# Transfers and Gram blocks of the first stream, and buffers of the output stage, in an eight-core AdaLN, attention and mixture-of-experts layer

### What does this kernel compute?

```python
mod = (silu(c) @ wmod).reshape(16, 6, 1, -1)       # sa, ca, ga, sb, cb, gb
ga, gb = (sign * max(|.|, 0.25) of each)
h = layernorm(x) * (1 + ca) + sa
q, k, v = h @ Wq, h @ Wk, h @ Wv                   # 16 heads of 64
energy = einsum('nahd,nbhd->nab', q, k)            # heads a, b; summed over the positions h
att = softmax(energy / 8, axis=2)
x = x + ga * (einsum('nab,nbsd->nasd', att, v).reshape(N, S, HID) @ Wo + bo)
h = layernorm(x) * (1 + cb) + sb
p = softmax(max(h @ gate_W + gate_b, 1e-4))        # 8 experts, two kept per token
w = max(p, 0.1) over its sum for the two kept
x = x + gb * sum_e w_e * (h @ expert_W[e] + expert_b[e]) / 2
```

### What does the change do?

In the first stream the load of Wq is issued when fourteen tiles have been modulated (six before); the row 2 of the modulation weights is loaded after the turn of the second sequence's second tile; the small constants follow row 3; the zero rows of the two outputs come from another zero region, after the last tile of the second stream. G_B of the first sequence is taken with G_A, tile by tile, and its three parts are copied out a little after G_A's. In both layer norms epsilon is the bias of the square root and has no operation of its own.

In the output stage there are four `xo` and three `h2b` for the first 24 tiles (three and two after), the further ones in the home of expert 3. Expert 3 is therefore loaded late, behind the first seven gathers, and expert 5 early, right behind expert 4 (before, 3 was loaded behind 2, and 5 behind the gathers). The routing scratch of the first sequence moves to the home of expert 3 too.

```diff
-ST, FC = 4, 2
-X1 = 5
+ST, FC = 3, 2
+X1 = 4
...
-NXO = 3
-XO = [i % NXO for i in range(NU)]
+NXO, NH2 = 4, 3
+LENT = 24
+XO = [i % NXO for i in range(LENT)] + [i % (NXO - 1) for i in range(NU - LENT)]
+H2 = [i % NH2 for i in range(LENT)] + [i % (NH2 - 1) for i in range(NU - LENT)]
+def uses(table, b, end):
+    return sum(x == b for x in table[:end])
+def before(table, i):
+    return max((m for m in range(i) if table[m] == table[i]), default=None)
...
+    xo += [at(f"xo{NXO - 1}", [128, HID], F32, 3 * W16 + 8192)]
+    h2b += [at(f"h2b{NH2 - 1}", [128, HID], BF16, 3 * W16 + 12288)]
...
-    RTS = [Routing(0, 5 * W16), Routing(1, WO_AT)]
+    RTS = [Routing(0, 3 * W16), Routing(1, WO_AT)]
...  # TensorE, gram_first and gram_rest
             m = gram(u, BANK_A, G_A)
+            if n == 0:
+                m = gram(u, BANK_B, G_B)
...
-            for u in us:
-                gram(u, BANK_B, G_B)
+            if n:
+                for u in us:
+                    gram(u, BANK_B, G_B)
...  # VectorE, ln_stats and out_tile
-            v.wait_ge(v_st, ST * i + 3)
-            v.tensor_scalar_add(c[:, 13:14], c[:, 13:14], EPS_LN).then_inc(v_st, 1)
...
-            v.wait_ge(v_x1, b + 4)
-            v.tensor_scalar_add(c[:, 13:14], c[:, 13:14], EPS_LN).then_inc(v_x1, 1)
...  # ScalarE
-            s.activation(c[:, 14:15], c[:, 13:14], AF.Sqrt).then_inc(s_ln, 1)
+            s.activation(c[:, 14:15], c[:, 13:14], AF.Sqrt, bias=epsc).then_inc(s_ln, 1)
...
-            if i >= 2:
-                s.wait_ge(t_T2, i - 1)
-                s.wait_ge(d_h2w[i % 2], 16 * (i // 2))
+            if before(H2, i) is not None:
+                s.wait_ge(t_T2, before(H2, i) + 1)
+                s.wait_ge(d_h2w[H2[i]], 16 * uses(H2, H2[i], i))
...
                 for j in range(NT, NT + NXB - 1):
+                    if j == NT + NXB - 2:
+                        gram_out(OUT_B[:3])
                     ln_norm(j)
...  # GpSimd
-        g.wait_ge(v_ln, LN * 6)
+        g.wait_ge(v_ln, LN * 14)
         g.dma_start(WQ, wview(dwq)).then_inc(d_wq, 16)
+        g.wait_ge(t_T, NT + 2)
+        mod_row(2, WMB[0], d_wmj)
+        g.wait_ge(t_row2, 2)
+        mod_row(3, WMB[0], d_wmj)
         g.dma_start(trib, dtri).then_inc(d_cst2, 16)
...
-        g.wait_ge(t_ga, 1)
-        mod_row(2, WMB[0], d_wmj)
-        g.wait_ge(t_row2, 2)
-        mod_row(3, WMB[0], d_wmj)
...
         load_expert(2)
-        load_expert(3)
         g.wait_ge(t_o, NT)
...
         load_expert(4)
+        g.wait_ge(t_v, V_HALF0)
+        load_expert(5)
         for i in range(LEAD):
             gather(i)
-        load_expert(5)
+        g.wait_ge(d_x1w[NXO - 1], 16 * uses(XO, NXO - 1, NU))
+        g.wait_ge(d_h2w[NH2 - 1], 16 * uses(H2, NH2 - 1, NU))
+        g.wait_ge(s_h2, LENT)
+        g.wait_ge(t_T2, LENT)
+        load_expert(3)
...  # SyncE
         for i in range(NXB, NU):
             ln_load(i)
-            if i == NT - 3:
-                y.wait_ge(v_one, 3)
-                for n in range(N_SEQ):
-                    y.dma_start(dout[n][0:TRASH, :], zero).then_inc(d_z, 16)
-                    y.dma_start(h2scr[n][0:TRASH, :], zerob).then_inc(d_z, 16)
+        zeros()
...
         for i in range(NU):
             x1_store(i)
-            if i and i + 2 < NU:
-                out_load(i + 2)
+            while loaded < NU and (before(XO, loaded) or 0) < i:
+                out_load(loaded)
+                loaded += 1
             if i:
                 h2_store(i - 1)
```

More of the change, by code:

```diff
@@ L65 @@
 NXB = 4
-NXO = 3
-XO = [i % NXO for i in range(NU)]
-XON = [i // NXO + 1 for i in range(NU)]
+NXO, NH2 = 4, 3
[6 more added lines that the diff above has]
+    return max((m for m in range(i) if table[m] == table[i]), default=None)
 VALUES = [(0, v % 8, v // 8, None) for v in range(NT)]
@@ L176, in build_program @@
     RE = WO_AT + W16
-    xo = [at(f"xo{i}", [128, HID], F32, RE + 4096 * i) for i in range(NXO)]
-    h2b = [at(f"h2b{i}", [128, HID], BF16, RE + 12288 + 2048 * i) for i in range(2)]
+    xo = [at(f"xo{i}", [128, HID], F32, RE + 4096 * i) for i in range(NXO - 1)]
+    xo += [at(f"xo{NXO - 1}", [128, HID], F32, 3 * W16 + 8192)]
+    h2b = [at(f"h2b{i}", [128, HID], BF16, RE + 12288 + 2048 * i) for i in range(NH2 - 1)]
+    h2b += [at(f"h2b{NH2 - 1}", [128, HID], BF16, 3 * W16 + 12288)]
     h2T = at("h2T", [128, NCHUNK, 128], BF16, RE + 16384)
@@ L193, in build_program @@
     nid = at("nid", [128, HID], BF16, RE + 20480)
-    zero = at("zero", [128, HID], F32, WO_AT)
-    zerob = at("zerob", [128, HID], BF16, WO_AT + 4096)
     top = RE + 18432
@@ L227, in build_program @@
     ffst = lnst[0:2]
+    epsc = place_at("epsc", [128, 1], F32)
     bd8 = place_at("bd8", [128, 128], BF16)
@@ L255, in __init__ @@
             self.Q2 = own("rQQ", [128, 2, NT, NEXP])
+            self.T = own("rT", [128, NEXP, NT])
+            self.I = own("rI", [128, NEXP, NT])
+            assert self.off == off + 4096
+            self.off = off
+            self.rhs = [own(f"rrhs{i}_", [128, 4, 5, NJ], BF16) for i in range(2)]
+            self.off = off + 4096
+            self.je = own("rje", [128, NJ, NEXP])
+            self.off = off + 4096
+            self.oh = [own(f"roh{i}_", [128, 4, 128], BF16) for i in range(2)]
             self.wk = own("wpick", [128, 2 * NT])
@@ L259, in __init__ @@
             self.j = own("sj", [128, 2 * NT])
-            self.T = own("rT", [128, NEXP, NT])
-            self.I = own("rI", [128, NEXP, NT])
             self.e = own("re", [128, 4 * NEXP])
             self.E = own("rE", [128, NJ])
-            self.je = own("rje", [128, NJ, NEXP])
             self.val = own("rval", [128, 2 * NT, 5], BF16)
             self.iota = own("riota", [128, 128], BF16)
-            self.oh = [own(f"roh{i}_", [128, 4, 128], BF16) for i in range(2)]
-            self.rhs = [own(f"rrhs{i}_", [128, 4, 5, NJ], BF16) for i in range(2)]
             self.oj = [own(f"roj{i}_", [128, 4, NJ], BF16) for i in range(2)]
-            assert self.off <= off + W16
-    RTS = [Routing(0, 5 * W16), Routing(1, WO_AT)]
+            assert self.off <= off + W16 // 2
+    RTS = [Routing(0, 3 * W16), Routing(1, WO_AT)]
     psA = nc.alloc_psum_tensor("psA", [128, 1024], F32).ap()
@@ L325, in build_program @@
     d_x1w = [sem(f"d_x1w{i}") for i in range(NXO)]
-    d_h2w = [sem(f"d_h2w{i}") for i in range(2)]
+    d_h2w = [sem(f"d_h2w{i}") for i in range(NH2)]
     d_ex = [sem(f"d_ex{e}") for e in range(NEXP)]
@@ L520, in gram_rest @@
             us = range(4 * c, 4 * c + 4)
[L521 to L524, removed]
-            for u in us:
-                gram(u, BANK_B, G_B)
+            if n and c == 0:
+                t.wait_ge(s_t, 2 * NCHUNK)
+                t.wait_ge(v_mid, 1)
+            if n:
+                for u in us:
+                    gram(u, BANK_B, G_B)
             if c == 0:
@@ L665, in turn2 @@
                 m = t.transpose(psT[:, 128 * k:128 * k + 128],
-                                h2b[i % 2][:, 128 * k:128 * k + 128], id128[:])
+                                h2b[H2[i]][:, 128 * k:128 * k + 128], id128[:])
             m.then_inc(t_T2, 1)
@@ L984, in out_tile @@
             v.wait_ge(t_o, i + 1)
-            v.wait_ge(d_xo[XO[i]], 16 * XON[i])
+            v.wait_ge(d_xo[XO[i]], 16 * uses(XO, XO[i], i + 1))
             v.tensor_add(x, x, psAB[i % 2]).then_inc(v_x1, 1)
@@ L1046, in weigh @@
             if n == 0:
-                v.wait_ge(t_v, V_HALF0)
+                v.wait_ge(t_v, NT)
             else:
@@ L1190, in combine @@
                 v.wait_ge(d_y[ORDER[i - NYS][0]], 16 * NTH[i - NYS])
-            elif 1 <= i <= NXO:
-                v.wait_ge(d_x1w[i - 1], 16 * XO.count(i - 1))
+            elif 1 <= i < NXO:
+                v.wait_ge(d_x1w[i - 1], 16 * uses(XO, i - 1, NU))
             elif i == 4:
-                for k in range(2):
-                    v.wait_ge(d_h2w[k], 16 * NT)
+                for k in range(NH2 - 1):
+                    v.wait_ge(d_h2w[k], 16 * uses(H2, k, NU))
             elif i == 5:
@@ L1199, in combine @@
                                    gb2[n], ALU.mult, ALU.mult).then_inc(v_y, 1)
+        v.memset(epsc, EPS_LN).then_inc(v_one, 1)
         v.memset(onesb, 1.0).then_inc(v_one, 1)
-        v.memset(zero, 0.0).then_inc(v_one, 1)
-        v.memset(zerob, 0.0).then_inc(v_one, 1)
         v.memset(nid, 0.0).then_inc(v_nid, 1)
@@ L1288, in ln_std @@
             c = lnst[i % NXB]
+            if i == 0:
+                s.wait_ge(v_one, 1)
             s.wait_ge(v_st, ST * i + ST)
-            s.activation(c[:, 14:15], c[:, 13:14], AF.Sqrt).then_inc(s_ln, 1)
+            s.activation(c[:, 14:15], c[:, 13:14], AF.Sqrt, bias=epsc).then_inc(s_ln, 1)
         def ln_norm(i):
@@ L1312, in gram_first_out @@
             s.wait_ge(t_ga, n + 1)
-            if n == 0:
-                s.wait_ge(d_z, 64)
-            else:
+            if n:
                 s.wait_ge(t_t, 2 * NCHUNK)
@@ L1321, in gram_rest_out @@
```

(48 more changed lines are left out.)

### Where does the old version spend its time?

The page is one execution under the profiler, slowest core; times in us unless marked ns, Lnnn a source line. Parts: engine busy times, 40 slices in busy tenths (PEclk is TensorE's granted clock), DMA queues, the critical chain, the costliest instruction groups (busy, mean ns, idle before and its releaser), DMA issues.

```text
span 1001.5 us, 16989 instructions; the slowest of 8 cores (981.0 to 1001.5 us)
## 1 busy us (share of the span) xinstructions
PE 841.3 (84%) x5200; PEld 409.2 (41%) x5200; DVE 429.5 (43%) x908; ACT 509.0 (51%) x1055; POOL 220.3 (22%) x183
## 2 busy tenths in 40 slices
PE   2563678898999898999969836979998999998983
PEld 0231344455544443444424423534444444443441
DVE  4374646521213634555589536722232222322321
ACT  4253536632335634555544424446666566665651
POOL 0010000000000000000000300255555656555452
PEclk9878789999999998999979956979999999999997
DMA  8799373188576399666835999579898989998897
GB/s 253 253 189 236 89 168 116 43 149 138 93 111 129 56 186 266 211 210 160 241 133 162 261 222 169 77 150 179 163 188 155 187 156 183 167 183 158 165 165 119
DMA packets 58779, 166.28 MB, mean 166 GB/s; under 512 B 7668, under 2 KB 7684, under 8 KB 58696
## 3 DMA queue, kind: packets, MB, share of 16 engines
q0 software_dynamic: 35616, 95.14, 56.7%
q1 hardware_dynamic: 23080, 70.06, 21.4%
HBM read 131.32 MB, written 67.64 MB: 199 GB/s over the span
## 4 chain that ended last, share of the span: by engine, by line
DMA 40%; PE 31%; DVE 11%; issue 10%; ACT 5%; SPq 2%; POOL 1%; DVEq 0%; POOLq 0%; ACTq 0%
DMA out<-ysb,idx 26%; PE psC L568 6%; DMA h2scr<-h2b 4%; DMA xb<-x 4%; PE psA L632 3%; PE psB L632 3%; PE psA L650 2%; PE psC L632 2%; DMA WM<-wmod 2%; DMA out<-xo 2%; PE psB L749 2%; PE psB L650 2%; DVE lnst L901 2%; SPq L1573 2%; PE psA L749 2%
## 5 line engine op out<-in xcount | busy, mean ns | idle before, releaser
L1473 POOL DMA_INDIRECT out<-ysb,idx x78 | 124.5, 1597 | 192.5 <-DMA out<-ysb,idx 118.3
L1438 ACT ACTIVATE hgT<-psC,shift,scale 128x128 bf16<-128x128 bf16 x312 | 113.0, 469 | 81.3 <-PE psC L729 81.3
L749 PE MATMUL psB<-EXP,hgT 128*128 x624 | 147.1, 391 | 2.7 <-ACT hgT L1438 2.4
L749 PE MATMUL psA<-EXP,hgT 128*128 x624 | 147.0, 390 | 2.0 <-ACT hgT L1438 1.7
L1438 ACT ACTIVATE hgT<-psT,shift,scale 128x128 bf16<-128x128 bf16 x312 | 113.0, 469 | 66.5 <-PE psT L729 66.5
L1198 DVE SCALAR_TENSOR_TENSOR ysb<-psB,wsl,gb 128x1024 f32<-128x1024 f32 x39 | 50.1, 1284 | 129.0 <-PE psB L755 109.6
L1198 DVE SCALAR_TENSOR_TENSOR ysb<-psA,wsl,gb 128x1024 f32<-128x1024 f32 x39 | 50.1, 1284 | 120.9 <-PE psA L755 104.3
L1459 POOL DMA_INDIRECT hg<-h2scr,idx x78 | 76.9, 986 | 110.2 <-issue 109.7
L1372 ACT ACTIVATE h2b<-xo,lnst 128x1024 bf16<-128x1024 f32 x32 | 39.7, 1241 | 119.9 <-DVE lnst L1005 77.7
L749 PEld LDWEIGHTS psB<-EXP,hgT 128*128 128x128 bf16 x624 | 61.1, 100 | 72.3 <-issue 11.2
L749 PEld LDWEIGHTS psA<-EXP,hgT 128*128 128x128 bf16 x624 | 61.0, 100 | 71.8 <-issue 11.2
(11 more groups left out here) (230 smaller groups left out, 1171.2 us busy)
## 6 DMA issues: line engine op xcount, KB each, us to landing
xb<-x SPq DMA_DIRECT2D x32, 512.0 KB, 7.6
xo<-x SPq DMA_DIRECT2D x32, 512.0 KB, 5.2
EXP<-expw POOLq DMA_DIRECT2D x8, 2048.0 KB, 30.6
out<-xo SPq DMA_DIRECT2D x32, 512.0 KB, 4.5
WM<-wmod SPq DMA_DIRECT2D x16, 512.0 KB, 18.9
h2scr<-h2b SPq DMA_DIRECT2D x32, 256.0 KB, 5.6
WMB<-wmod POOLq DMA_DIRECT2D x2, 2048.0 KB, 22.0
WM<-wmod POOLq DMA_DIRECT2D x2, 2048.0 KB, 23.4
```

Of the source, the lines that this page charges most:

```text
L749: t.matmul(halves(y)[h], hgT[i % 3][:, k, :], pieces[w][0], start=(k == 0), stop=False)
L1438: m = s.activation(hgT[i % 3][:, k, :], psH[i % 2][:, 128 * k:128 * k + 128], AF.Identity, bias=shift[:, k, n:n + 1], scale=scale[:, k, n: ...
L1473: g.indirect_dma_start(dout[n], bass.IndirectOffsetOnAxis(idx[n][:, j:j + 1], 0), ysb[i % NYS], None, compute_op=ALU.add).then_inc(d_y[n], 16)
```

### How long did it take before?

| | before |
|---|---|
| time, median of 3 (lowest to highest) | 1008.67 us (999.97 to 1013.47) |
| the profiled execution: its own time; span in the profile | 1003.04 us; 1001.5 us |
| spans of the eight cores | 981.0 to 1001.5 us |
| busy, share of the span: PE; DVE; ACT; POOL | 84%; 43%; 51%; 22% |
| the chain that ended last, by engine | DMA 40%, PE 31%, DVE 11%, issue 10%, ACT 5% |
| of it, by line | DMA out<-ysb 26%, h2scr<-h2b 4%, xb<-x 4%, WM<-wmod 2%, out<-xo 2% |
| issue to landing, median | xb<-x 7.6 us, xo<-x 5.2 us, WQ<-wq 26.8 us, EXP<-expw 30.6 us, h2scr<-h2b 5.6 us |

### Did it help?

The kernel now needs 3.1% less time.

| | before | changed |
|---|---|---|
| time, median (lowest to highest) | 1008.67 us (999.97 to 1015.87, 5 runs) | 973.32 us (971.01 to 1020.17, 5 runs) |
| changed over before | 1 | 0.9685, 95% interval 0.9619 to 0.9752 |
| the profiled execution: its own time; span | 1003.04 us; 1001.5 us | 1020.17 us; 1018.6 us |
| issue to landing, median: xb<-x; EXP<-expw; h2scr<-h2b | 7.6; 30.6; 5.6 us | 5.3; 27.7; 4.6 us |

The changed kernel is faster by 3.15%. In some executions of any of these kernels some cores show a lower granted clock and end later: ratios leave these executions out, and where a profiled one is of this kind (the changed kernel's, in which cores 2 and 3 end at 1009.4 and 1018.6 us and the others at 960.9 to 970.1, and that of the run with the buffers alone put back) the stages concerned are read from the other six cores.

What follows compares the result with a forecast made beforehand. The prediction saw the first stream held by waits for tiles, the second by TensorE, and the output stage largely by TensorE. Terms 14 + 1 + 5 + 6 + 3 - 2 = 27 us took 1008.7 to 982 us, between 964 and 1000.

Steps and rivals of the forecast that it cites:

- first stream: transfers moved: First stream, 45 to 139 us: moving Wq's load and others later wins 14 of VectorE's 22 us wait for tiles.
- first stream: epsilon add: VectorE chain of the first stream: dropping one small operation is worth at most 2 us over sixteen tiles, counted 1.
- second stream: Gram blocks moved: Three bank B blocks, 6.9 us of TensorE, leave a stretch where it is busy 83.7 of 95 us; counted 5.
- output stage: buffers, experts' loads: Further buffers and one expert load less at the start give 6 us before 480 us, and 3 us after.
- output stage: epsilon add: Output stage's layer norm: the prediction named no gain there; its epsilon term covered only sixteen tiles.
- zero rows in their new place: Behind the stream, beside Wvt and mod row 3: the zero rows take 2 us back.
- the 6 us counted for the stage's first half: Output stage before 480 us: buffers and one expert load less should give 6 of TensorE's 9.4 us free.
- two experts' loads follow each other: Output stage: experts 4 and 5 back to back hold loads and stores; with Wq's delay, 1017 us; over 2% slower 0.04.

### Why the time fell, and where the forecast was off

The forecast was 982 us, between 964 and 1000; it is 973. Its sum was 27 us; at the end of the output stage the changed kernel is 27.7 us ahead, and by the ratio of the times it gains 3.15%, about 32 us of 1008. The 4 us between lie in no stage that the rows separate: the profiled execution of the kernel before took 1003.04 us, and its times go from 999.97 to 1015.87. The terms of the sum were not as counted:

| term, us | counted | measured |
|---|---|---|
| first stream: transfers moved | 14 | 11.2 with the epsilon add still in place, 15.1 without it |
| first stream: epsilon add | 1 | 5.4 with the transfers moved, 1.5 without |
| second stream: Gram blocks moved | 5 | 0.6 to 2.3 |
| output stage: buffers, experts' loads | 9 | 6.2 |
| output stage: epsilon add | 0 | 2.1 |
| zero rows in their new place | -2 | 0 |

The sum came out close because the misses cancel: the Gram blocks and the output stage's buffers and loads gave less than counted, the epsilon add gave more, and the zero rows in their new place cost nothing. That is luck, and that the 14 lies near what the transfers gave is in part luck too: it was counted of 22.0 us that VectorE waits for tiles from 45 to 139 us, but the first stream ends at 120, and only 13.6 of the 22.0 lie in it.

**The main cause is the first stream's transfers.** In the kernel before, Wq (2 MB as stored) and the zero rows (1.5 MB of writes) were in flight between 70 and 97 us beside the stream's tiles. The DMA engines were busy 92% of the stretch from 45 to 103 us, and a tile of x came after 18.3 us. With the first stream's transfers put back into the changed kernel, and nothing else, the first copy out of the Gram banks, which marks the end of that stream, goes from 103.6 to 118.7 us, of 120.2 in the kernel before, and VectorE's wait for tiles in that stream from 3.3 to 17.9 us (13.6 before; all waits on core 3). The forecast had this mechanism.

What it put down to Wq's load is only in part Wq's doing. With Wq alone put back the first copy came 6.2 us later, with the zero rows alone 3.3, with all transfers 15.1. (The four small constants, 180 KB that load right behind Wq in that last run, were not separated; row 2 of the modulation weights was issued only at 119.6 us there and has no part in it.) Alone, Wq's delay is nearly given back (1.7 us at the end of the second stream), as the forecast said of the move: Wq meets the first tiles of the second stream now, where VectorE's wait is 9.7 us, and 5.7 with Wq alone put back. The zero rows moved to a place where no cost of theirs shows: they land in about 5 us there, against 14.6 and 17.3 before, and from the first Gram copy to the last it is 111.2 us with them and 112.5 with the zero rows alone put back. The 2 us counted for them did not come. The Trainium skill, "Trainium Kernel Development and Optimization", section Key Constraints, says that DMAs issued from different engines run on the same 16 DMA engines and interleave. The trace agrees: Wq is issued by GpSimd and the tiles of x by SyncE, and with Wq alone put back the first stream's wait for tiles rose from 3.3 to 9.2 us.

**The step that failed is the epsilon add** of the layer norm, taken as one small operation, "worth 2 us over sixteen tiles at most", and counted as 1; for the output stage it was not counted at all. Its busy time, 0.15 us, would give 2.4 us over sixteen tiles. But the add needs the aggregate just before it, and starts 0.31 us behind the start of it, where the reciprocal of an earlier tile, which does not need it, starts after 0.12. A tile falls from 3.60 to 3.28 us, and with the add put back alone the first copy comes 5.4 us later and the output stage takes 2.1 us more: 7.5 us in all, and some 8 by the ratios to the kernel before, 0.9764 and 0.9685, whose intervals overlap. The Trainium skill, "VectorE: DVE Perf Modes", section "The DRAIN you can't avoid", gives a test of eight copies in which a semaphore after each cost nothing extra. Here the add and its wait went together, so no run separates them, but the two took 0.32 us a tile, twice the add's busy time; for this chain the measurement decides.

This gain also hangs on the other. With all transfers put back but no epsilon add, the first copy comes at 118.7 us, 1.5 before the kernel with both: while the tiles come late, VectorE's shorter chain ends in a longer wait, 17.9 us for tiles in the first stream against 13.6. With the transfers where they were, the bound of 2 us would have held in the first stream.

**The Gram blocks** of the set G_B, moved into the first stream, were counted by what leaves TensorE in the second, 6.9 us, and 5 of it as gain. TensorE did become less busy in the second stream (92.95 us of 111, and 99.18 with the blocks put back), but it waits 6.2 us more there for ScalarE's copies. A busy share of 83.7 in 95 us had been read as a bound by TensorE; with the blocks put back alone the second stream ends 2.3 us later than in the changed kernel, and 0.6 later than in another run whose streams are the changed kernel's, no more.

**The output stage** went from 243.1 to 234.4 us, close to the 9 that were counted, for other reasons in part: the further buffers and the exchange of two experts' loads give 6.2, the epsilon add 2.1. The exchange (expert 3 no longer loaded at the stage's start) brings the eighth tile 6.5 us forward by itself; the buffers add nothing up to the sixteenth tile, and then save 3.7 us by the twentieth, where experts 4 and 5 now load one right after the other. With the buffers alone put back the stage takes 4.2 us longer, and with the exchange put back too another 2.5 (six cores). So the 6 us counted for the stage's first half came, but from the exchange; that two experts' loads follow each other had been named as a danger, and the buffers take up most of it. The 4% that the chain of waits gave to the stores of h2, some 40 us, was no measure of the gain.

### What carries over to other kernels?

A stream of tiles that meets two large transfers at once can lose more than the sum of what each costs alone; look at the DMA share of that very stretch, move what is not needed yet behind it, and expect part of it back where it lands. Price an operation in a dependent chain by start to start, with the wait for its input, and not by its busy time: 0.15 us of add were 0.32 us a tile. What leaves a busy engine is a gain only as far as no other engine's wait ends just behind it.

### What did the runs show of the hardware?

The cost of the transfers was not additive here: 6.2 us for Wq and 3.3 for the zero rows alone, 15.1 for all together (with the small constants, which no run separates). The granted TensorE clock of the stretch from 45 to 103 us, as a share of full speed, was 0.72 to 0.87 on the eight cores of the kernel before, 0.76 to 0.87 with all transfers back and the old zero rows, and 0.88 to 0.94 in the changed kernel; TensorE was busy 27.4, 30.5 and 38.2 us of the 58 on core 3. The clock does not explain the time: with the Gram blocks put back it was 0.81 to 0.94, and the first copy came at 104.2 us all the same.

An issue can hold SyncE. The last of four stores of zeros took 8.12 us to issue, at 77.5 us, when it came from the new region beside Wq and the tiles (7.2 to 8.8 us on the eight cores), 0.76 us from the old zero tiles in the same place, and 0.99 us from the new region at 162 us. What it waited for no row shows; the new form writes the same zeros in more and smaller packets (9220 under 2 KB in the whole run, against 7684). Between the two forms the first copy differs by 1.9 us (118.7 and 120.6).
